# Cross attention of layers 2 and 3 rewritten for 32-row tiles of TensorE

## The diff under test

The keys are spread over 4 heads (EACH) instead of 16, and each score product takes 32 rows of queries and keys (a lane of four heads) and writes 256 columns; the four lanes have a PSUM bank each. One maximum over all four banks replaces one for each query tile. The transposed products and their masks are placed ahead of the transposes of the maxima, and the maxima are subtracted by 32-row products. ScalarE copies the values instead of GpSimd. The biases of values and output are added by products with the identity, and layer 3's low-rank products accumulate in one bank with 16 times the whole weights, which ScalarE scales by 1/16 in one instruction. The lines removed are those of the kernel above; the diff is cut to what replaces them.

```diff
-    pool.tensor_copy(net.of_pair[:].rearrange("p g (j c) -> p (g j) c", j=2),
-         consts["of_head"].unsqueeze(2).to_broadcast([P, 16, C])).then_inc(made, 1)
+    pool.tensor_copy(net.of_pair[:].rearrange("p u (j c) -> p (u j) c", j=2),
+         consts["of_part"].unsqueeze(2).to_broadcast([P, 4, C])).then_inc(made, 1)
...
+    kT, kz = sb("kT", [P, C]), sb("kz", [P, EACH, C])
+    low_ps, k_ps, v_ps, hT_ps, q_ps = ps[:, 0, :], ps[:, 1, 0:C], ps[:, 3, 0:P], ps[:, 6, 0:S], ps[:, 7, 0:S]
+    mT_ps, y_ps = ps[:, 0, :].bitcast(BF16)[:, 0:S], ps[:, 0, 0:S]
+    o_ps, oTT_ps, onT_ps = ps[:, 1, :].rearrange("p (g s) -> p g s", s=S), ps[:, 2, :], ps[:, 3, 0:S]
+
+    def lane(i):
+return slice(32 * i, 32 * i + 32)
...
 @block.gpsimd
 def _(pool):
+    if lora:
+        pool.tensor_scalar(ident16[:], ident, float(R), None, ALU.mult).then_inc(ident16_ready, 1)
     pool.memset(vb[:], 0.0).then_inc(cleared, 1)
...
     pool.wait_ge(k_ready, 1)
+    pool.tensor_tensor(kz[:], kT[:].unsqueeze(1).to_broadcast([P, EACH, C]), net.of_lane.unsqueeze(2).to_broadcast([P, EACH, C]),
+                       ALU.mult).then_inc(kz_ready, 1)
 @block.tensor
 def _(pe):
     pe.wait_ge(net.loaded[name], 16)
     if lora:
         for n, (_, left, right) in enumerate(low_parts):
+            pe.matmul(low_ps[:, n * P:(n + 1) * P], w[left], w[right], start=(n == 0), stop=False)
+        pe.wait_ge(ident16_ready, 1)
+        pe.matmul(low_ps, ident16[:], w["whole"], start=False, stop=True).then_inc(merged_psum, 1)
+        pe.wait_ge(merged_ready, 1)
+    pe.matmul(k_ps, W["Wk"], net.ctxT[:, 0:C], start=True, stop=True).then_inc(k_psum, 1)
+    pe.matmul(v_ps, net.ctxT2[:, 0, :], W["Wv"], start=True, stop=False)
+    pe.matmul(v_ps, ident, w["bv"], start=False, stop=True).then_inc(v_psum, 1)
+    if lora:
+        pe.wait_ge(k_ready, 1)
+        pe.wait_ge(vb_ready, 2)
+        for i in range(LANES):
+            pe.matmul(ps[:, i, 0:EACH * C], ident_bf, net.late_context[:], start=True, stop=False)
+    pe.wait_ge(h_ready, T)
+    for t in range(T):
+        last = pe.transpose(hT_ps[:, t * P:(t + 1) * P], h[:, t, :], ident)
+    last.then_inc(hT_psum, 1)
+    pe.wait_ge(hT_ready, 1)
+    pe.matmul(q_ps, W["Wq"], hT[:], start=True, stop=True).then_inc(q_psum, 1)
+
+    pe.wait_ge(q_ready, 1)
+    pe.wait_ge(kz_ready, 1)
+    if not lora:
+        pe.wait_ge(vb_ready, 2)
+    for t in range(T):
+        for i in range(LANES):
+            last = pe.matmul(ps[:, i, t * EACH * C:(t + 1) * EACH * C], qT[lane(i), t * P:(t + 1) * P], kz[lane(i)],
+                             start=(t == 1 or not lora), stop=True)
+    last.then_inc(s1_psum, 1)
+    for u in range(2):
+        for i in range(LANES):
+            pe.matmul(ps[:, 4 + i, u * S:(u + 1) * S], kz[lane(i), 2 * u:2 * u + 2, :], qT[lane(i), :],
+                      start=(u == 0), stop=False)
+    if lora:
+        for i in range(LANES):
+            pe.matmul(ps[:, 4 + i, :].rearrange("p (u s) -> p u s", u=2)[:, :, 0:C], ident_bf,
+                      net.early_rows[:].rearrange("p (u s) -> p u s", u=2), start=False, stop=False)
+    pe.wait_ge(m_step, 4)
+    for t in range(T):
+        last = pe.transpose(mT_ps[:, t * P:(t + 1) * P], mparts[:, t, :], ident_bf)
+    last.then_inc(mT_psum, 1)
+    pe.wait_ge(mT_ready, 1)
+    for u in range(2):
+        for i in range(LANES):
+            last = pe.matmul(ps[:, 4 + i, u * S:(u + 1) * S], net.of_pair[lane(i), u, :], mT[lane(i), :], start=False, stop=(u == 1))
+            if u == 1 and i % 2 == 1:
+                last.then_inc(s2_psum, 1)
+    for t in range(T):
+        pe.matmul(y_ps[:, t * P:(t + 1) * P], ident, w["bo"], start=(t == 0), stop=False)
+    pe.wait_ge(cleared, 4)
+    for n in range(2):
+        pe.wait_ge(s2_read, n + 1)
+        for g in range(4 * n, 4 * n + 4):
+            last = pe.matmul(o_ps[32 * (g % 4):32 * (g % 4) + 32, n, :], vb[:, g, :], pT[:, g, :], start=True, stop=True)
+    last.then_inc(o_psum, 1)
+    pe.wait_ge(oT_ready, 1)
+    for t in range(T):
         for a in range(2):
+            last = pe.transpose(oTT_ps[:, (2 * t + a) * P:(2 * t + a + 1) * P], oT[:, a, t * P:(t + 1) * P], ident)
+    last.then_inc(oTT_psum, 1)
+    pe.wait_ge(on_ready, 1)
+    for t in range(T):
+        last = pe.transpose(onT_ps[:, t * P:(t + 1) * P], o[:, t * PAIRS:(t + 1) * PAIRS, :, :].rearrange("p g j d -> p (g j d)"), ident)
+    last.then_inc(onT_psum, 1)
+    pe.wait_ge(onT_ready, 1)
+    for t in range(T):
+        last = pe.matmul(y_ps[:, t * P:(t + 1) * P], onT[:, t * P:(t + 1) * P], W["Wo"], start=False, stop=(t == T - 1))
+    last.then_inc(y_psum, 1)
 @block.scalar
 def _(act):
     act.wait_ge(net.loaded[name], 16)
+    if lora:
+        act.wait_ge(merged_psum, 1)
+        act.mul(merged[:], low_ps, 1.0 / R).then_inc(merged_ready, 1)
     act.wait_ge(k_psum, 1)
+    act.activation(kT[:], k_ps, ACT.Identity, bias=w["bk"]).then_inc(k_ready, 1)
+    act.wait_ge(v_psum, 1)
+    act.wait_ge(cleared, 4)
+    for j in range(2):
+        rows = slice(C * j, C * j + C)
+        act.copy(vb[rows, :, D8 * j:D8 * j + D8], v_ps[rows].rearrange("p (g j d) -> p g j d", j=2, d=D8)[:, :, j, :]).then_inc(vb_ready, 1)
+    act.wait_ge(hT_psum, 1)
+    act.copy(hT[:], hT_ps).then_inc(hT_ready, 1)
+    act.wait_ge(q_psum, 1)
+    act.activation(qT[:], q_ps, ACT.Identity, bias=w["bq"]).then_inc(q_ready, 1)
+    act.wait_ge(mT_psum, 1)
+    act.copy(mT[:], mT_ps).then_inc(mT_ready, 1)
+    for n in range(2):
+        act.wait_ge(s2_psum, n + 1)
+        act.activation(pT[:, 4 * n:4 * n + 4, :], ps[:, 4 + 2 * n:6 + 2 * n, :].rearrange("p a (u s) -> p (a u) s", u=2), ACT.Exp,
                        scale=scale).then_inc(s2_read, 1)
+    act.wait_ge(o_psum, 1)
+    act.copy(oT[:], o_ps).then_inc(oT_ready, 1)
+    act.wait_ge(onT_psum, 1)
+    act.copy(onT[:], onT_ps).then_inc(onT_ready, 1)
 @block.vector
 def _(dve):
     norm_scales(dve, net, norm_step)
+    dve.wait_ge(norm_step, NORM_STEPS)
+    normalise(dve, net, 0, h, h_ready)
+    dve.wait_ge(s1_psum, 1)
+    dve.tensor_reduce(nmax[:].rearrange("p i t c -> p (i t c)"), ps[:, 0:4, :].rearrange("p a (h c) -> p (a h) c", c=C), X, ALU.max,
+                      negate=True).then_inc(s1_read, 1)
+    dve.wait_ge(s1_read, 1)
+    dve.wait_ge(cleared, 2)
+    parts = [mparts[:].rearrange("p t (i x) -> p i t x", x=32)[:, :, :, EACH * j:EACH * (j + 1)] for j in range(3)]
+    own = Steps(dve, m_step, 0, 4)
+    own.done(dve.tensor_copy(parts[0], nmax[:]))
+    own.settle()
+    own.done(dve.tensor_tensor(nrest[:], nmax[:], parts[0], ALU.subtract))
+    own.settle()
+    own.done(dve.tensor_copy(parts[1], nrest[:]))
+    own.settle()
+    own.done(dve.tensor_tensor(parts[2], nrest[:], parts[1], ALU.subtract))
+    own.close()
+    dve.wait_ge(oTT_psum, 1)
+    ov = oTT_ps.rearrange("p (g e) -> p g e", e=32)
+    dve.reciprocal(rden[:], ov[:, :, 2 * D8:2 * D8 + 2]).then_inc(inverted, 1)
+    dve.wait_ge(inverted, 1)
+    dve.tensor_tensor(o[:], ov[:, :, 0:2 * D8].rearrange("p g (j d) -> p g j d", j=2),
+                      rden[:].unsqueeze(3).to_broadcast([P, T * PAIRS, 2, D8]), ALU.mult).then_inc(on_ready, 1)
+    dve.wait_ge(y_psum, 1)
+    own = Steps(dve, tail_step, 0, RESIDUAL_STEPS)
+    residual(own, net, 0, y_ps.rearrange("p (t d) -> p t d", t=T))
+    own.close()
...
+"whole": np.concatenate([a["L3_xattn_Wq"].T, a["L3_xattn_Wf"][:P].T, a["L3_xattn_Wf"][P:].T, a["L3_xattn_Wp"].T], axis=1),
```

More of the change, by code:

```diff
@@ L1091, in cross_attention @@
     R = 16
+    LANES, EACH = 4, 4
     ident, ident_bf = net.ident, net.ident_bf
@@ L1094, in cross_attention @@
     with layer(nc, net, name) as (sem, sb):
[L1095 to L1103, removed]
+        h, hT, qT = sb("h", [P, T, P]), sb("hT", [P, S]), sb("qT", [P, S])
+        kT, kz = sb("kT", [P, C]), sb("kz", [P, EACH, C])
@@ L1104, in cross_attention @@
         vb = sb("vb", [P, PAIRS, 32])
         pT = sb("pT", [P, PAIRS, S])
-        nmax, nrest = sb("nmax", [P, T, H16]), sb("nrest", [P, T, H16])
+        nmax, nrest = sb("nmax", [P, LANES, T, EACH]), sb("nrest", [P, LANES, T, EACH])
         mparts, mT = sb("mparts", [P, T, P], BF16), sb("mT", [P, S], BF16)
         oT = sb("oT", [P, 2, S])
-        rden = sb("rden", [P, T * PAIRS, 2])
-        o = sb("o", [P, T * PAIRS, 2, D8])
+        rden, o = sb("rden", [P, T * PAIRS, 2]), sb("o", [P, T * PAIRS, 2, D8])
@@ L1128, in cross_attention @@
[L1128 to L1132, removed]
+        low_parts = (("Wq", "Aq", "Bq"), ("Wk", "Af", "Bk"), ("Wv", "Af", "Bv"), ("Wo", "Ap", "Bp"))
+        if lora:
+            ident16, merged = sb("ident16", [P, P]), sb("merged", [P, 4 * P])
+            ident16_ready, merged_psum, merged_ready = sem("ident16_ready"), sem("merged_psum"), sem("merged_ready")
+            W = {full: merged[:, n * P:(n + 1) * P] for n, (full, _, _) in enumerate(low_parts)}
+        else:
+            W = w
@@ new lines, in cross_attention @@
```

(131 more changed lines are left out.)

29 lines of the change are left out of this document (1 added, 28 removed).

## The computation

```python
def _L2_xattn_ref(q, k, v, Wq, bq, Wk, bk, Wv, bv, Wo, bo):   # q: 256 x 128 a core; k = v: context, 64 x 128
    Q = _split_heads(q @ Wq.T + bq)                            # 16 heads of 8
    K = _split_heads(k @ Wk.T + bk)
    V = _split_heads(v @ Wv.T + bv)
    scores = jnp.einsum('bhqd,bhkd->bhqk', Q, K) / jnp.sqrt(jnp.float32(D_K))
    attn = jax.nn.softmax(scores, axis=-1)
    ctx = jnp.einsum('bhqk,bhkd->bhqd', attn, V)
    return ctx.transpose(0, 2, 1, 3).reshape(B, S, D_MODEL) @ Wo.T + bo

def _L3_xattn_ref(x, feature, Wq, bq, Aq, Bq, Wf, bf, Af, Bf, Wp, bp, Ap, Bp):
    def lora_linear(x, W, b, A, B):
        return x @ W.T + b + x @ A.T @ B.T * (1.0 / 16.0)      # rank 16
    ...
    mask = jnp.tril(jnp.ones((T, S), bool))                    # 256 x 64: query t sees keys up to t
    att = jax.nn.softmax(jnp.where(mask, att, -jnp.inf), axis=-1)
    ...
    return lora_linear(y, Wp, bp, Ap, Bp)

x = x + _L2_xattn_ref(_layernorm(x), ctx, ctx, ...)
x = x + _L2_ffn_ref(_layernorm(x), ...)
x = x + _L3_attn_ref(_layernorm(x), ...)
x = x + _L3_xattn_ref(_layernorm(x), ctx, ...)
x = x + _L3_ffn_ref(_layernorm(x), ...)
```

## Baseline

| | before |
|---|---|
| time, median of 3 runs | 461.82 us (457.71 to 467.78) |
| the profiled execution's own time | 464.21 us |
| its span on the slowest core (core 3) | 462.9 us |
| spans of the 8 cores | 448.0 to 462.9 us |
| PE busy, share of the span | 333.0 us, 72% |
| DVE busy | 205.4 us, 44% |
| ACT busy | 132.5 us, 29% |
| POOL busy | 77.6 us, 17% |
| granted TensorE clock, core 3 | 0.801 |

### One profiled run, no edit

The page is one execution under the profiler, slowest core; times in us unless marked ns, Lnnn a source line. Parts: engine busy times, 40 slices in busy tenths (PEclk is TensorE's granted clock), DMA queues, the critical chain, the costliest instruction groups (busy, mean ns, idle before and its releaser), DMA issues. The chain is left out here.

```text
span 462.9 us, 6521 instructions; the slowest of 8 cores (448.0 to 462.9 us)
## 1 busy us (share of the span) xinstructions
PE 333.0 (72%) x2294; PEld 226.5 (49%) x2294; DVE 205.4 (44%) x687; ACT 132.5 (29%) x295; POOL 77.6 (17%) x98
## 2 busy tenths in 40 slices
PE   2599997795176873737767758599767675775996
PEld 1377774583063552413242446488642453343785
DVE  3835776657746623684542054212256323205000
ACT  3256546442011241001330232212114321123441
POOL 1402221000003000001013000185220004000492
PEclk9889999755568996675996858979978976675699
DMA  7960000000000008920000000990081000000200
GB/s 172 281 229 2 1 1 2 0 0 0 3 1 1 1 1 236 323 78 0 0 1 0 1 1 6 149 204 11 1 314 48 3 0 2 0 0 1 91 1 11
DMA packets 11504, 25.24 MB, mean 55 GB/s; under 512 B 968, under 2 KB 8400, under 8 KB 10192
## 3 DMA queue, kind: packets, MB, share of 16 engines
q1 hardware_dynamic: 11472, 24.83, 19.6%
HBM read 24.63 MB, written 0.20 MB: 54 GB/s over the span
## 5 line engine op out<-in xcount | busy, mean ns | idle before, releaser
L1573 PE MATMUL psum<-L_ffn_hT,experts_L_ffn 128*128 128x256 f32 x192 | 54.2, 434 | 2.0 <-DVE L_ffn_hidden L1647 2.0
L1573 PEld LDWEIGHTS psum<-L_ffn_hT,experts_L_ffn 128*128 128x128 f32 x192 | 41.8, 221 | 10.7 <-issue 3.3
L1561 PE MATMUL psum<-L_ffn_hidden,experts_L_ffn 128*128 128x256 f32 x128 | 31.9, 388 | 5.0 <-POOL L_ffn_hidden L1519 5.0
L1561 PEld LDWEIGHTS psum<-L_ffn_hidden,experts_L_ffn 128*128 128x128 f32 x128 | 24.9, 195 | 8.8 <-POOL L_ffn_hidden L1519 5.4
L128 DVE TENSOR_TENSOR x<-x,psum 128x512 f32<-128x512 f32 (+1 forms) x8 | 4.4, 551 | 52.4 <-PE psum L1596 40.1
L1647 DVE TENSOR_TENSOR L_ffn_hidden<-L_ffn_gate,psum 128x512 f32<-128x512 f32 x17 | 11.7, 687 | 35.5 <-ACT L_ffn_gate L1609 35.4
L1519 POOL TENSOR_TENSOR L_ffn_hidden<-L_ffn_hidden,L_ffn_spread 128x512 f32<-128x512 f32 x16 | 20.0, 1266 | 38.0 <-DMA L_ffn_spread<-scratch 28.1
L1005 DVE TENSOR_REDUCE L_attn_nmax<-psum 128x16 f32<-128x2048 f32 x9 | 20.5, 2287 | 9.6 <-PE psum L780 5.2
L1525 POOL TENSOR_TENSOR L_ffn_hidden<-L_ffn_hidden,L_ffn_spread 128x512 f32<-128x512 f32 x16 | 19.7, 1259 | 14.1 <-DMA L_ffn_spread<-scratch 13.7
L1609 ACT ACTIVATE L_ffn_gate<-psum 128x512 f32<-128x512 f32 x17 | 10.2, 597 | 40.9 <-PE psum L1573 40.9
L950 ACT ACTIVATE L_attn_p<-psum 128x1024 f32<-128x1024 f32 x18 | 17.5, 1022 | 12.2 <-PE psum L808 12.2
(11 more groups left out here) (436 smaller groups left out, 669.9 us busy)
## 6 DMA issues: line engine op xcount, KB each, us to landing
experts_L_ffn<-in_L_ffn_experts SPq DMA_DIRECT2D x4, 1536.0 KB, 18.4
L_ffn_spread<-scratch SPq DMA_DIRECT2D x8, 512.0 KB, 13.0
experts_L_ffn<-in_L_ffn_experts SPq DMA_DIRECT2D x4, 1024.0 KB, 10.2
w_L_attn<-in_L_attn SPq DMA_DIRECT2D x1, 1360.5 KB, 11.4
x<-in_x SPq DMA_DIRECT2D x4, 256.0 KB, 6.6
experts_L_ffn<-in_L_ffn_experts SPq DMA_DIRECT2D x4, 256.0 KB, 6.4
L_ffn_spread<-scratch SPq DMA_DIRECT2D x1, 1024.0 KB, 4.9
w_L_xattn<-in_L_xattn SPq DMA_DIRECT2D x1, 833.0 KB, 17.3
```

What stands on the lines that cost most here:

```text
L1561: last = pe.matmul(y_ps, piece(n, j, parts - 1), hidden[:, n % RING, j, :], start=not started, stop=(n == steps - 1 and j == PAIR - 1))
L1573: last = pe.matmul(up_ps(n, i)[:, j * S:(j + 1) * S], piece(n, j, i), hT[:], start=True, stop=True)
```

## A guess before measuring

Both cross attentions were taken as one serial chain, TensorE's two score passes its long links. About 7.5 us gained in each took 461.8 less 15 to 447 us, between 440 and 455; over 2% faster 0.86.

## On the chip

The kernel now needs 3.3% less time.

The kernel after takes 446.04 us (median of 4 runs, 445.17 to 462.54), against 463.03 us for the kernel before with the runs made beside it. The ratio is 0.9671, 95% interval 0.9618 to 0.9725. The run of 462.54 us was a disturbed one, and the ratio leaves it out. The profiled execution took 446.82 us.

What follows compares the result with a forecast made beforehand.

Steps and rivals of the forecast that it cites:

- The sum: Both cross attentions: about 7.5 us gained in each; 461.8 less 15 is 447 us.
- First pass: Layer 2's first score pass takes 2.3 us where 6.77 stood; with the maximum 4.6 against 8.0, 3.4 saved.
- Second pass: Layer 2, behind the maxima: transposed products run while VectorE works, 4.4 us for 9.0, another 4.6 saved.
- One maximum: Behind layer 2's first score pass: one maximum over 2048 columns, 2.29 us, now unoverlapped.
- biases in PSUM: Layer 2's cross attention: the bias addition in SBUF goes, 0.4 us.
- Layer 3's head: Ahead of layer 3's scores: float32 product of about 2 us, wide copy, and copies before the input's transposes; 2.5 us longer.
- The tail: Output products and transposes behind the exponents, before at full clock, now probably run at low clock: 1 us back.
- what follows only starts earlier: Behind the cross attentions: bound by its own chain, should start earlier by the same amount as they gain.
- The way to the other side: If lanes don't overlap, the low clock lasts into the feed-forward parts, layer 3's head costs 5 us: near 464 us.

## Review

### Why the prediction was right, and where its reasons were not

**The sum held.** It was 447 us, between 440 and 455; measured were 446.0. About 7.5 us were forecast from each of the two cross attentions. For layer 3 the terms don't add up to that: 9.6 saved, less 2.5 for the longer head and 1 for the tail, with 0.4 for the bias, is 6.5 us. With layer 2 alone rewritten the kernel took 452.3 us, a ratio of 0.9779 (0.9725 to 0.9832), or 10.2 us less; with layer 3 alone 454.9 us, 0.9834 (0.9787 to 0.9882), or 7.7 us less.

**The main cause** is that TensorE's two float32 score passes take little of the serial chain now. The first pass forms the scores whose maxima VectorE takes, the second forms them again, transposed, for the exponents. Both stood on the chain, on the slowest core mostly at the low clock. The 32-row products, four of which run at once, shorten both, and the new order moves the second to where VectorE works. A kernel with products of all 128 rows, and with the transposed ones behind the maxima again, but with everything else of the change, took 462.4 us, a ratio to the kernel before of 1.0033 (0.9994 to 1.0072). In it the two passes of layer 2 took 6.75 and 6.44 us, both on the chain; in the changed kernel the first takes 2.09 us and the second, 1.56 us, runs under the maximum.

**First pass.** The forecast was 2.3 us for 6.77, estimated from four 32-row products of 512 columns that took 1.14 us at full clock; 2.09 us was measured, at a granted clock of 0.50. Full rows (products of all 128 rows) in the same place took 6.75 us at a granted clock of 0.55, 3.2 times as long. As eight full-row products took 3.62 us at a clock of 1.00, the factor at one clock is about 3.5, an estimate (3.62 against half of 2.09). The Trainium skill, "TensorE: Matmul & The Clock Gate", section "Why this matters for your kernels", gives 3.07 times for four 32-row tiles at 512 columns; the traces here, at 256 columns, lie somewhat above it.

**Second pass: the size held, its reason only in part.** The prediction put its saving, 4.6 us in layer 2, to running the transposed products while VectorE works. The stretch did shrink so, from 8.96 us to 4.11 us from the end of the last maximum to the end of the last exponent. But the order gave only 2.2 of these 4.9 us: with 32-row products and the old order the stretch was 6.27 us. What follows it then got 0.7 us shorter, and the kernel took 447.6 us, 1.5 us more than the changed one and not to be told from it (ratios to before 0.9687 and 0.9671, each plus or minus 0.0054). With the new order and full rows it took 452.5 us, and the second pass of layer 2, 3.62 us long, was hidden still. So each of the two parts nearly does the other's work on the second pass. By the medians, undone alone they cost 6.5 and 1.5 us, 8 us in sum; undone together 16.3 us. The other 8.3 us are the interaction; the lengths of the changed stretches give 8.6 us (5.4 in layer 2, 3.2 in layer 3), the ratios to before 11 us, with an interval of about 7 to 16, an estimate from the intervals of the four.

**One maximum, biases in PSUM, the smaller spread of the keys:** the forecast charged the single maximum with 2.29 us, about 1 us more than what stood behind the first pass before, and that is what it took; it gave 0.4 us to the bias and nothing to the spread. All of them with the new layer 3 head stand in the kernel of 462.4 us, which is not faster than the one before. Its exponents also wait for the whole second pass, which those before did not, so the small parts may give a little that this hides. In the kernel with full rows the wide spread of the keys was ready 0.8 us before the first score product of layer 2, so the smaller one gives nothing on the chain. The others were not run one by one, and what each gives stays open.

**Layer 3's head** was forecast 2.5 us longer; it grew from 8.09 to 10.69 us, 2.6 us. The product with 16 times the identity takes 2.08 us and the wide copy 0.60. With the merge put back on VectorE alone, the head took 8.58 us and the kernel 443.6 us: this part of the change costs about 2 us and is better left out.

**The tail** was forecast 1 us longer a stage for the low clock. From the last exponent's end to the residual it grew by 0.3 us in layer 2 (5.05 to 5.35) and by 0.7 us in layer 3 (5.56 to 6.29).

**What the prediction did not see.** It worked the savings out on the slowest core and took them for all. On a core whose clock rose early the old first pass took 5.09 us, not 6.77, and layer 2's stage 26.4 us, not 29.6. There the change gives 5 us in layer 2, and 8 us on the slow one. In layer 3, with its feed-forward part, it gives 7.5 us on two cores and 3 to 4 on the other six. The slowest cores of the two profiles got 8.5 and 7.5 us from the changed stretches, as forecast. Yet the mean over the cores fell nearly as much as the kernel's time, by 14.0 us (454.4 to 440.4), and only 10.8 of them lie in the changed stretches. The prediction held that what follows only starts earlier; by the same means, layer 2's feed-forward part, whose code is unchanged, took 2.1 us less. The part ahead of the changed stages took 1.9 us less (the cores after differ by 6 us there), and the rest 0.9 us more. Why is not shown, so it is in part luck that the sum comes so close.

**The way to the other side**, near 464 us, did not come: the lanes overlapped, the head grew by 2.6 us and not 5, and the clock at the start of layer 2's feed-forward part was higher than before (0.62 to 0.65 for 0.54), not lower.

### What to carry to other kernels

Where a pass over zero-padded heads stands on a serial chain, cut it into 32-row products first; whether it was moved off the chain too was then a matter of 1.1 us in layer 2 and 0.4 us in layer 3 here. Undo the parts of a change singly and together before naming one as the cause: here they cost 8 us in sum when undone singly, and 16.3 us together. A float32 product with a scaled identity over 512 columns cost 2.1 us at the low clock, and the copy behind it 0.6 us, so an addition belongs in it only where TensorE waits anyway.

### What the runs showed of the hardware beyond that

The same short stage gets another clock on another core. The same full-row first pass of layer 2 ran at a mean of 0.55 on one core and at 0.72 on another. Layer 2's old stage, with both passes in full rows, varied from core to core (26.4 to 29.6 us), and the new one, with little work for TensorE, hardly did (21.1 to 21.5 us). The Trainium skill, "TensorE: Matmul & The Clock Gate", section "What's actually happening", says that the array is throttled by default and that activity releases it; the windows agree, as the full-row kernel on core 1 was at 0.72 in its first pass and at 1.00 in the second, which follows without a gap. With the order undone as well, the second pass (core 6) ran at 0.57 and took 6.44 us for 3.62, where TensorE had first waited for the maximum and its splitting, with nothing but two transposes to do in 4.13 us.

A change can move the clock of the next, unchanged stage. These are windows of core 1 over the first 10 us of layer 2's feed-forward part, before:

```profile
268.64:278.64 10.00, 7.09 (x21) 5.70 (x22) 6.41 (x47) 3.85 (x5) 0.33 (x3) 0.54 0.00 1
```

and after:

```profile
257.45:267.45 10.00, 6.65 (x22) 5.13 (x22) 6.42 (x48) 4.44 (x6) 0.34 (x3) 0.65 0.00 1
```

All 8 cores had 0.54 before and 0.62 to 0.65 after. As the clock has two levels, full and half, 0.11 more over 10 us is 2.2 us less at the low one, an estimate from these two rows. With the new stage in layer 3 alone the window stayed at 0.54 on all cores, and with it in layer 2 alone it had 0.60 to 0.65. But with the order alone undone the same window had 0.52 to 0.53 and the stage was nevertheless short (59.2 to 63.4 us), so how much of the 2 to 3 us that this stage got shorter comes from that clock stays open.
